# A four-network graph kernel: one edge tile in 64 moves from the gather engine to single-row transfers issued by SyncE

## The diff under test

One tile of every 64 (tile numbers 63, 127, ... 767, twelve in each pass, 72 in all) is no longer gathered by POOL. SP fetches it with 128 transfers of one row each. The row number is a value in one of SP's registers; registers are loaded from a list in SBUF, 32 at a time. Two ring slots are kept for these tiles, number 63 and a new number 64, used in turn.

In the passes with `arrivals`, SP's work is interleaved: it passes on four arrivals, then issues 8 of the 128 rows. After the last 8 it waits until all 128 have landed, and only then signals the tile and goes on to the next. In PASS_L2 SP issues the rows without passing arrivals on. SP gets eight short loads at the start for the lists; VectorE gets two memsets, three more instructions on the slot list (each time that `steps_of` runs), and three small ones that change the lists for the later passes. ScalarE's loop in PASS_L2 covers 128 tiles a turn and not 64.

```diff
+BY_ROW = RING - 1
+ROW_SETS, ROW_PARTS = 3, 4
+ROW_SET = ROW_PARTS * RING
+ROWS_A_QUAD = P * QUAD // RING
...
-        G = sb("G", [P, RING, W1])
+        G = sb("G", [P, RING + 1, W1])
...
+        one_by_one = sb("one_by_one", [P, ROW_SETS * P], I32)
+        rel_by_one = sb("rel_by_one", [P, ROW_SETS * P], I32)
...
-            return -(-(EF - u) // RD)
+            return len([t for t in range(u, EF, RD) if t % RING != BY_ROW])
+
+        def nth_use(t):
+
+            return t // RING if t % RD == BY_ROW % RD else t // RD
...
+            for to, name in ((one_by_one, "src"), (rel_by_one, "edge_type_16")):
+                tile = a[name][0:ROW_SETS * ROW_SET * P].rearrange("(c j t e) -> j c t e", c=ROW_SETS, j=ROW_PARTS, e=P)
+                for j in range(ROW_PARTS):
+                    sp.dma_start(to[32 * j:32 * j + 1, :].rearrange("p (c e) -> p c e", e=P), tile[j:j + 1, :, BY_ROW, :]) \
+                        .then_inc(s_ones, 16)
...
-            def arrivals(k, tiles, fetched):
-
-                def one(r, u):
-                    sp.wait_ge(s_g[u], 16 * (k * uses(u) + r + 1))
+            def row_slot_free(k, c, j):
+
+                done = k * S + (j - 2) * RING + BY_ROW + BLK
+                sp.wait_ge(s_mm, max(done, 1) + c * ROW_SET)
+
+            def row_numbers(listed, c, j, q, rows):
+                _, row = nc.values_load_multi_w_load_instructions(
+                    listed[32 * j:32 * j + 1, bass.ds(c * P + q * ROWS_A_QUAD, RD)],
+                    engines=[mybir.EngineType.SP], min_val=0, max_val=rows - 1,
+                    skip_runtime_bounds_check_because="it lies in its table as every index of a gather does")
+                return row
+
+            def fetch(k, j, q, table, row):
+                for e in range(q * ROWS_A_QUAD, (q + 1) * ROWS_A_QUAD):
+                    sp.dma_start(G[e:e + 1, BY_ROW + j % 2, 0:D], table[bass.ds(row[e % RD], 1), :]) \
+                        .then_inc(s_row[k][j % 2], 16)
+
+            def arrivals(k, tiles, fetched, table, listed):
+
+                def one(c, t):
+                    if t % RING == BY_ROW:
+                        j = t // RING
+                        sp.wait_ge(s_row[k][j % 2], 16 * P * (c * (ROW_PARTS // 2) + j // 2 + 1))
+                    else:
+                        sp.wait_ge(s_g[t % RD], 16 * (k * uses(t % RD) + c * nth_use(ROW_SET + t % RD) + nth_use(t) + 1))
                     sp.sem_inc(s_arr[k], 1)
 
-                with sp.Fori(0, FEED) as r:
-                    for u in range(RD):
-                        one(r, u)
-                for u in range(tiles - FEED * RD):
-                    if FEED * RD + u < fetched:
-                        one(FEED, u)
+                with sp.Fori(0, ROW_SETS) as c:
+                    for j in range(ROW_PARTS):
+                        for q in range(RING // QUAD):
+                            t = j * RING + q * QUAD
+                            for u in range(QUAD):
+                                if (t + u) % RING != BY_ROW:
+                                    one(c, t + u)
+                            if q == 0:
+                                row_slot_free(k, c, j)
+                            if q * ROWS_A_QUAD % RD == 0:
+                                row = row_numbers(listed, c, j, q, table.shape[0])
+                            fetch(k, j, q, table, row)
+                        one(c, j * RING + BY_ROW)
+                for t in range(ROW_SETS * ROW_SET, tiles):
+                    if t < fetched:
+                        one(ROW_SETS, t - ROW_SETS * ROW_SET)
                     else:
                         sp.sem_inc(s_arr[k], 1)
 
-            arrivals(PASS_L0, ET, EF)
+            sp.wait_ge(s_ones, 16 * 2 * ROW_PARTS)
+            sp.wait_ge(s_hst, 16 * stores(N0))
+            arrivals(PASS_L0, ET, EF, h_rows, one_by_one)
...
+            sp.sem_inc(s_list1, 1)
...
+            by_tile = by_src[0:ROW_SETS * ROW_SET * KC].rearrange("(x j t c) k -> j x t (c k)", x=ROW_SETS, j=ROW_PARTS, c=KC)
+            sp.wait_ge(s_list1, 2)
+            for j in range(ROW_PARTS):
+                sp.dma_start(rel_by_one[32 * j:32 * j + 1, :].bitcast(F32).rearrange("p (x e) -> p x e", e=P),
+                             by_tile[j:j + 1, :, BY_ROW, :]).then_inc(s_ones3, 16)
+            for q in range(2):
+                sp.wait_ge(s_ts[q], 16 * (1 + (BLK + 1 - q) // 2))
+            with sp.Fori(0, ROW_SETS) as c:
+                for j in range(ROW_PARTS):
+                    row_slot_free(PASS_L2, c, j)
+                    for q in range(RING // QUAD):
+                        if q * ROWS_A_QUAD % RD == 0:
+                            row = row_numbers(one_by_one, c, j, q, BLK * P * R)
+                        fetch(PASS_L2, j, q, t_rows, row)
...
-                    gather(G[:, t % RING, 0:D], table, ix[:, t:t + 1]).then_inc(s_g[t % RD], 16)
+                    if t % RING != BY_ROW:
+                        gather(G[:, t % RING, 0:D], table, ix[:, t:t + 1]).then_inc(s_g[t % RD], 16)
...
+            V.memset(one_by_one[:], 0)
+            V.memset(rel_by_one[:], 0)
...
+                odd = tau[at, 0:steps].bitcast(I32)
+                link(V.tensor_single_scalar(odd, to_b[at, :], 2 * RING - 1, ALU.bitwise_and))
+                link(V.tensor_single_scalar(odd, odd, RING + BY_ROW, ALU.is_equal))
                 link(V.tensor_single_scalar(to_b[at, :], to_b[at, :], RING - 1, ALU.bitwise_and))
+                link(V.tensor_tensor(to_b[at, :], to_b[at, :], odd, ALU.add))
...
+            V.scalar_tensor_tensor(one_by_one[:], one_by_one[:], float(R), rel_by_one[:], ALU.mult, ALU.add) \
+                .then_inc(s_list1, 1)
...
+            link(V.tensor_copy(rel_by_one[:], rel_by_one[:].bitcast(F32)))
+            link(V.tensor_single_scalar(rel_by_one[:], rel_by_one[:], 8, ALU.logical_shift_right))
...
+                    slot = u
+                    if u == BY_ROW:
+                        slot = BY_ROW + half
+                        act.wait_ge(s_row[PASS_L2][half], 16 * P * (i + 1))
+                    else:
+                        act.wait_ge(s_g[u % RD], 16 * (PASS_L2 * uses(u % RD) + turn * nth_use(RING + u % RD) + nth_use(u) + 1))
+            with act.Fori(0, ET // RING // 2) as i:
+                for half in range(2):
+                    attend(i, half, RING)
```

More of the change, by code:

```diff
@@ L354, in gnn_kernel @@
         s_g = [sem(f"s_g{u}") for u in range(RD)]
+        s_row = [[sem(f"s_row{k}_{q}") for q in range(2)] for k in range(3 + LAYERS)]
+        s_ones = sem("s_ones")
+        s_ones3 = sem("s_ones3")
+        s_list1 = sem("s_list1")
         s_mm = sem("s_mm")
@@ L525, in _ @@
             for l in range(LAYERS - 1):
-                arrivals(PASS_L1 + l, ET, EF)
+                for q in range(2):
+                    sp.wait_ge(s_hs[q], two_stores(q, G0 + l - 1))
+                arrivals(PASS_L1 + l, ET, EF, h_rows, one_by_one)
                 for i in range(NG):
@@ L529, in _ @@
                     sp.dma_start(group(rows_of, i), HSG[i % 2][:, 0:tiles(i), :]).then_inc(s_hs[i % 2], 16)
-            arrivals(PASS_L1 + LAYERS - 1, ET, EF)
+            for q in range(2):
+                sp.wait_ge(s_hs[q], two_stores(q, G2 - 1))
+            arrivals(PASS_L1 + LAYERS - 1, ET, EF, h_rows, one_by_one)
+            sp.sem_inc(s_list1, 1)
             t_out = t_rows.rearrange("(t p r) d -> p t (r d)", p=P, r=R)
@@ L552, in _ @@
                 .then_inc(s_rows3, 16)
+            by_tile = by_src[0:ROW_SETS * ROW_SET * KC].rearrange("(x j t c) k -> j x t (c k)", x=ROW_SETS, j=ROW_PARTS, c=KC)
[3 more added lines that the diff above has]
+                             by_tile[j:j + 1, :, BY_ROW, :]).then_inc(s_ones3, 16)
+            for q in range(2):
+                sp.wait_ge(s_ts[q], 16 * (1 + (BLK + 1 - q) // 2))
[6 more added lines that the diff above has]
+                        fetch(PASS_L2, j, q, t_rows, row)
             h_store(N2, lambda i: group(HN, i), s_hg, b("ln", N2))
-            arrivals(PASS_L3, T3, T3)
+            sp.wait_ge(s_ix, 3)
+            sp.wait_ge(s_hst, 16 * stores(N3))
+            arrivals(PASS_L3, T3, T3, h_rows, rel_by_one)
             out_of = out[0:NN_FULL * P].rearrange("(t p) d -> p t d", p=P)
@@ L697, in one_round @@
                     lists[ROW_SLOT:ROW_SLOT + 1, bass.ds(r * RD, steps)], engines=[mybir.EngineType.PE],
-                    min_val=0, max_val=RING - 1,
-                    skip_runtime_bounds_check_because="a slot is a tile's number modulo RING")
+                    min_val=0, max_val=RING,
+                    skip_runtime_bounds_check_because="a slot is a tile's number modulo RING, or RING itself")
                 _, upto = nc.values_load_multi_w_load_instructions(
@@ L1777, in _, with attend @@
             A.activation(alog[:, 1:2], alog[:, 0:1], ACT.Sigmoid, bias=ab2[:]).then_inc(s_att, 1)
-            def attend(i, n, more=0):
+            def attend(i, half, n, more=0):
```

(15 more changed lines are left out.)

3 lines of the change are left out of this document (added).

## What the kernel has to compute

```python
h = relu(layernorm(x)); x = x + (1 + eps) * h + segment_sum(h[src] * edge_weight[:, None], dst)
h = relu(layernorm(x)); x = x + gated(h)      # three rounds: m = h @ W[i]; agg = segment_sum(w * m[src], dst); GRU cell
h = relu(layernorm(x)); x = x + relu(sum over edges of alpha[rel] * (h @ w_rel[rel])[src] + ...)
h = relu(layernorm(x)); x = x + (h + mean of h over the neighbours) @ W.T + b    # edges grouped by src
```

## Baseline

| | |
|---|---|
| median of three runs | 6620.42 us (6615.54 to 6622.38) |
| the profiled execution | 6612.07 us, span 6610.3 us |
| granted TensorE clock, mean | 0.597 |
| busy: PE, DVE, ACT, POOL | 50%, 58%, 13%, 73% of the span |
| gathers into the ring | 4702 |

### Profiler output for the unedited kernel

The page is one execution under the profiler, slowest core; times in us unless marked ns, Lnnn a source line. Parts: engine busy times, 40 slices in busy tenths (PEclk is TensorE's granted clock), DMA queues, the critical chain, the costliest instruction groups (busy, mean ns, idle before and its releaser), DMA issues.

```text
span 6610.3 us, 79667 instructions
## 1 busy us (share of the span) xinstructions
PE 3327.4 (50%) x13560; PEld 2700.4 (41%) x13560; DVE 3827.1 (58%) x13360; ACT 860.0 (13%) x2167; POOL 4813.3 (73%) x5078
## 2 busy tenths in 40 slices
PE   3444446444447555555755554596454444444444
PEld 3333334333334444544444443343343333333333
DVE  6667666666666656666666664454454444444445
ACT  1000001000002111111211110143332333000000
POOL 6777776777773777777677777675777776777775
PEclk6555556555557667667767775696555555555555
DMA  5433332333331222222122222153222222222222
GB/s 143 108 106 106 108 108 75 75 74 75 74 75 50 54 53 52 53 53 53 45 52 53 52 52 53 53 211 134 53 52 52 53 53 55 53 53 53 53 53 59
DMA packets 259526, 469.64 MB, mean 71 GB/s; under 512 B 91602, under 2 KB 164531, under 8 KB 252836
## 3 DMA queue, kind: packets, MB, share of 16 engines
q0 software_dynamic: 158480, 310.78, 19.1%
q10 hardware_dynamic: 35040, 73.87, 3.7%
q1 hardware_dynamic: 65587, 80.28, 3.5%
HBM read 389.31 MB, written 77.27 MB: 71 GB/s over the span
## 4 chain that ended last, share of the span: by engine, by line
POOL 44%; DMA 22%; issue 16%; PE 13%; DVE 2%; ACT 1%; DVEq 0%; POOLq 0%; SPq 0%; ACTq 0%
POOL G L589 44%; DMA G<-h_rows,ix_src 20%; PE ps L692 13%; DMA G<-t_rows,pos 2%; PE ps L749 1%; DMA t_rows<-G 1%; ACT G L1785 0%; DVE bst L1068 0%; DVE HNA L1151 0%; ACT HG L1613 0%; POOLq L598 0%; POOL rstd L604 0%; ACT HNA L1613 0%; DVE gate L1046 0%; DMA out_x<-HS 0%
## 5 line engine op out<-in xcount | busy, mean ns | idle before, releaser
L589 POOL DMA_INDIRECT G<-h_rows,ix_src x3920 | 3740.7, 954 | 1314.3 <-issue 1035.9
L692 PE MATMUL ps<-G,M 128*128 x10000 | 2571.7, 423 | 3138.2 <-SPq L508 2476.1
L692 PEld LDWEIGHTS ps<-G,M 128*128 128x128 f32 x10000 | 2179.6, 311 | 3498.4 <-issue 3494.1
L1151 DVE TENSOR_TENSOR HNA<-HNA,ps 128x128 f32 (+1 forms) x3328 | 959.8, 288 | 1396.2 <-PE ps L692 1377.9
L1131 DVE TENSOR_SCALAR M<-irow,rel,w_l 128x128 f32<-128x128 f32 x3328 | 1216.1, 368 | 181.0 <-issue 174.4
L589 POOL DMA_INDIRECT G<-t_rows,pos x782 | 750.5, 960 | 263.4 <-issue 221.5
L1151 DVE TENSOR_TENSOR HTA<-HTA,ps 128x129 f32 x840 | 243.5, 290 | 529.1 <-PE ps L692 519.4
L1713 ACT ACTIVATE sorting<-sorting,pk 128x128 f32<-128x128 f32 x784 | 250.6, 390 | 1446.0 <-DVE sorting L1326 1443.5
L692 PE MATMUL ps<-sorting 128*128 128x128 f32 x1568 | 435.6, 374 | 1.5 <-ACT sorting L1713 1.3
L1785 ACT ACTIVATE G<-G,pk 128x128 f32<-128x128 f32 x782 | 313.3, 402 | 689.9 <-DMA G<-t_rows,pos 689.4
L1151 DVE TENSOR_TENSOR X<-X,ps 128x128 f32 x832 | 239.4, 288 | 245.8 <-PE ps L692 244.3
(11 more groups left out here) (259 smaller groups left out, 2141.1 us busy)
## 6 DMA issues: line engine op xcount, KB each, us to landing
G<-h_rows,ix_src POOLq DMA_INDIRECT x3920, 2.5
t_rows<-G SPq DMA_DIRECT2D x49, 1024.0 KB, 4.4
HTA<-in_edge_attr_n ACTq DMA_DIRECT2D x50, 500.0 KB
HTA<-in_edge_attr ACTq DMA_DIRECT2D x50, 500.0 KB
sorting<-q_flat ACTq DMA_DIRECT2D x98, 196.0 KB, 3.3
G<-t_rows,pos POOLq DMA_INDIRECT x782, 2.6
h_rows<-HNA SPq DMA_DIRECT2D x24, 256.0 KB, 2.3
h_rows<-HG SPq DMA_DIRECT2D x24, 256.0 KB, 2.3
```

Of the source, the lines that this page charges most:

```text
L589: return nc.gpsimd.indirect_dma_start(to, None, table, bass.IndirectOffsetOnAxis(ap=ix, axis=0))
L692: return nc.tensor.matmul(dst, lhsT, rhs, start=start, stop=stop, skip_group_check=True)
L1151: V.tensor_tensor(to, to, ps[:, u % SLOTS, 0:n], ALU.add).then_inc(s_add, 1)
```

## Timing with the edit

The kernel now needs 1.0% less time.

The changed kernel took 6552.6 us (median, 6548.8 to 6555.6) beside 6621.4 for the kernel before on the same chip: a ratio of 0.9897, with an interval from 0.988 to 0.9914. That is 69 us less, where 88 were forecast. It is faster, as forecast, and inside the stated range of 6518 to 6745 us, but above the 6520 to 6545 us that the forecast itself covered. Profiled it took 6555.6 us, with a span of 6553.8.

A forecast was written before the change was run, and what follows sets the result against it. The prediction took POOL's gathers to bound all six passes, with SP's new work fitting beside them. 6612.1 - 90.6 + 2.9 = 6524.4 us profiled, 8.3 more for the median, stated as 6532 us; range 6518 to 6745.

The forecast's parts named there:

- what is removed: Twelve POOL gathers in each of six passes, at that pass's pace: 90.6 us saved.
- SP fits: SP's serial work for 64 tiles takes 76.9 us against POOL's 78.8, 1.9 us to spare; forecast's chance 0.62.
- the last landing: SP's wait per 64 tiles until the last row has landed, after its issue: 1.9 us.
- signs that it named for being right: Row transfers 0.27 to 0.29 us, 64 tiles 78.8, gathers 1.25 apart with 0.3 waits, first gather near 55.4.
- those for being wrong: Gathers waiting for SP's arrivals, a row above 0.49 us, last landing well over 2, or POOL waiting for TensorE.
- the two terms: Gathers removed, 90.6 us saved, and extra VectorE work at the start, 2.9 us added.
- SP's eight loads: Short list loads at the start, some 3.2 us, covered before stores that already wait for ScalarE: no cost.
- d: Time of one single-row transfer on SP's queue: 0.275 us, ends 0.27 and 0.44; with 0.20 beside it, a row 0.475.
- P: SP's time for 64 tiles, 128 rows plus 16.1 us of other work: forecast 76.9 us.
- The rule that each us above POOL's time costs 12 us a pass: Each us of SP's 64-tile time above POOL's costs 36 us in passes 1, 2, 6 and 24 in 3, 4.
- The late tile: Tile 63 comes 3.8 plus 1.9 us after tile 62; POOL's 20 us of ring covers it.
- the rival in which POOL waits: Late TensorE stops POOL at each of 72 tiles; at 2 us each 144 us, 6676 us; chance 0.03.

The follow-up runs named there:

- nobody fetches the tile: Changed kernel, but SP issues no rows or register loads and signals the 64th tile at once, its data left out: 6525.5 us, ratio 0.9867.
- two more transfers: Changed kernel plus two 64-byte transfers into a spare tile behind each eight rows, in passes with arrivals: 6564.7 us, ratio 0.9932.
- SP busy, no transfers: Kernel without any rows, 64th tile's data left out, plus 48 unawaited SP signals behind each four arrivals: 6538.0 us, ratio 0.9889.
- rows behind single arrivals: Changed kernel with 2 or 3 rows behind each arrival, not 8 behind four (PASS_L2 unchanged): 6533.2 us, ratio 0.988; repeated on another chip, 6543.4, 0.9878.
- the changed kernel's second run: Changed kernel unaltered, run again for a second profile: 6544.0 us beside 6613.1 for the kernel before, ratio 0.9897.
- the tile late, nothing else: Kernel without any rows, 64th tile's data left out, plus 70 unawaited SP signals before that tile is signalled: 6528.7 us, ratio 0.9875.
- fine grain and early: Changed kernel with 2 or 3 rows behind each single arrival, all issued by the 57th tile of 64: 6533.1 us, ratio 0.9889.
- the rows earlier: Changed kernel with 9 or 10 rows behind each of the first 14 groups of four arrivals, none behind the last two: 6539.6 us, ratio 0.9893.
- one more transfer: Changed kernel plus one 64-byte transfer into a spare tile behind each eight rows, in passes with arrivals: 6538.2 us, ratio 0.9893.
- all gathers and the rows too: Changed kernel, but POOL gathers all 64 tiles and SP's rows go to a slot nobody reads: 6631.8 us, ratio 1.003.

## Review

### Why the prediction was right, and by what it was off

The account of who bounds the kernel, what is removed and where SP's time goes was right, and so was the sign of the outcome. That SP fits was partly luck: the row was priced too dear, the last landing and the arrivals too cheap. The forecast was 20 us too low for want of a term. Of the signs that it named for being right, the row (0.225 us, not 0.27 to 0.29), the 78.8 us for 64 tiles (80 in the first PASS_L1) and the gathers 1.25 us apart (1.27 there) did not come; of those for being wrong, one did, a landing of the last row well over 2 us, in PASS_L0.

**What is removed, and the start: right.** Without the rows the kernel gains 88 us; the two terms gave 90.6 - 2.9 = 87.7. The agreement to the microsecond is chance: the interval is 10 us, and the first PASS_L1, which should lose 15 us, is only 9.6 shorter in that kernel's trace (970.0 us from its first gather to its last, 979.6 before). The first gather starts at 55.8 us, forecast 55.4: it moved by 3.3 us, and POOL's first wait for VectorE grew from 1.11 to 3.56. SP's eight loads cost nothing, as said: POOL's row behind that wait starts 3.6 us later than before, and nothing is added from there to the first gather.

**SP's time for 64 tiles: the mechanism right, the row too dear.** d is 0.225 us and not 0.275, so the single row lies well below the transfer of 125 partitions and the end of 0.27 that the prediction took for the floor. The rest of a row is 0.18, so a row is 0.41 and not 0.475, and a load of 32 registers 2.03 and not 2.31. An arrival is dearer, 0.07 us from one signal to the next where nothing is waited for, and not 0.05. The spare time can be read off. In the stretch of PASS_L0 SP waited 88.7 us for arrivals in 850, some 8 us in 64 tiles; in the first PASS_L1 133.3 in 900, some 12.

```profile
SPq L551 <- DMA G<-h_rows,ix_src: 88.7, 78, 4.4
SPq L551 <- DMA G<-h_rows: 28.8, 10, 5.1
```

```profile
SPq L551 <- DMA G<-h_rows,ix_src: 133.3, 161, 2.7
SPq L551 <- DMA G<-h_rows: 15.6, 12, 1.9
```

P is then 79.2 - 8.3 = 71 us in PASS_L0 and 80 - 12 = 68 in the next, where 76.9 were forecast. Two more transfers per eight rows confirm it: they follow each other at 0.32 us (the profile shows no register instruction ahead of these, which is why my 0.408 for them was too much), so 32 cost 10.2 us; 71 + 10.2 = 81.2 is the turn of 81.5 read above, and 68 + 10.2 = 78 still fits in the other passes. The rule that each us above POOL's time costs 12 us a pass held as well, 28 us worked out and 28.7 found. One constant was low: the last landing in PASS_L0 is 2.9 us, 28.8 / 10, not 1.9. At the prediction's row of 0.475 PASS_L0 would have been at P = 71 + 128 x 0.067 = 79.6 us, at the bound. The margin of 1.9 us that the prediction had was none there; it was the cheaper row that kept SP from being the bound, and nothing shown before the change said that it would be cheaper. That is luck. In PASS_L2 SP isn't near a bound either: it waited 132.8 us in 11 turns for the slot, 12 us each.

```profile
SPq L532 <- PE ps L769: 132.8, 11, 23.3
```

**The step that failed: "SP fits" was taken to mean that SP costs nothing.** The sum had no term for arrivals that are passed on late while SP still keeps up on average. It costs 9 to 13 us with signals in place of rows, and spreading the same rows behind single arrivals gives 10 to 12 back. The trace shows where it is paid. POOL's gathers in 850 us of the first PASS_L1: before, without the rows, in the changed kernel, and in fine grain.

```profile
L589 POOL DMA_INDIRECT G<-h_rows,ix_src x679 | 644.1, 949 | 206.9 <-issue 179.2 <-PE ps L692 18.0 <-SPq L508 9.8
```

```profile
L650 POOL DMA_INDIRECT G<-h_rows,ix_src x675 | 644.5, 955 | 205.8 <-issue 177.5 <-PE ps L754 14.6 <-SPq L548 13.7
```

```profile
L665 POOL DMA_INDIRECT G<-h_rows,ix_src x669 | 647.5, 968 | 204.0 <-issue 186.0 <-SPq L551 10.1 <-PE ps L769 7.9
```

```profile
L671 POOL DMA_INDIRECT G<-h_rows,ix_src x675 | 645.1, 956 | 205.9 <-issue 178.4 <-PE ps L775 15.3 <-SPq L561 12.2
```

POOL's idle time per gather is the same 0.305 us in all four; the instruction itself grows from 949 to 968 ns on average. Of this, 6 ns are there without any row, and 12 more come with the rows and go with the fine grain. 12 ns on 770 gathers are 9 us in this pass. The rest of the cost is spread thin: between the traces of the changed kernel's second run and the kernel without rows, on the same chip, are 16.4 us, of which the first PASS_L1 has 8.8, the two passes behind it 2.3 and 1.5, and the three stretches between these four passes together 3.5.

The traces also show which gathers grow. Not all do: the median is 944 to 947 ns in every run. In this pass VectorE works out places for another edge order beside its steps, in 98 turns that each end in a CAST of 128 x 8 numbers. Where that CAST starts 0.78 to 1.18 us behind the start of a gather, the gather ends when the CAST does. One such case, where the gather runs from 1235.40 to 1236.66 us and the CAST from 1236.46 to 1236.65:

```profile
1234.14 0.95 POOL L665 DMA_INDIRECT G<-h_rows,ix_src  x1 [0.31 <-issue]
...
1235.40 1.26 POOL L665 DMA_INDIRECT G<-h_rows,ix_src  x1 [0.30 <-issue]
...
1236.46 0.19 DVE L1402 CAST pos<-pos_f 128x8 int32<-128x8 f32 x1
```

In the changed kernel 45 of the 98 CASTs start in that stretch of a gather, and these gathers take 1157 ns on average; the gathers in which a CAST starts earlier, 46, take 946. By run, for the first PASS_L1 (casts in that stretch, what the gathers that end within 0.015 us of a CAST's end take above 0.945 us each, and the time from the first gather to the end of the last):

| kernel | casts of 98 | us added | the pass, us |
|---|---|---|---|
| before (782 gathers) | 7 | 0.7 | 979.6 |
| nobody fetches the tile | 5 | 1.2 | 970.0 |
| the tile late, nothing else | 20 | 4.3 | 969.7 |
| rows behind single arrivals, two runs | 23, 20 | 4.0, 3.7 | 970.2, 972.1 |
| fine grain and early | 28 | 5.3 | 971.1 |
| the rows earlier | 31 | 6.0 | 972.8 |
| one more transfer | 29 | 5.2 | 973.7 |
| SP busy, no transfers | 49 | 9.4 | 975.8 |
| changed, two runs | 45, 39 | 9.6, 8.4 | 978.9, 978.8 |
| two more transfers | 41 | 9.3 | 976.9 |
| all gathers and the rows too (782 gathers) | 43 | 9.1 | 992.2 |

Spread evenly over a gather's 1.25 us, 98 x 0.4 / 1.25 = 31 would fall there. With arrivals passed on at once, 7 and 5 do. The reading that fits is that VectorE's steps then follow the gathers at a nearly fixed distance, and that late arrivals move the steps, and with them the CASTs, while POOL's gathers keep their beat. A helper's lateness would so reach an engine that never waits for it. It would also say why the cost doesn't grow with the size of the bursts (the rows earlier and one more transfer have bigger ones than the changed kernel, and lose less in this pass): what counts is where the CASTs fall. A difference of 3 ns in the median of all gathers between runs, 2.3 us a pass, stands beside it. No experiment moved or removed the CAST by itself: that gathers end with it is seen in every trace, that SP's lateness puts it there is argued from the counts.

**The late tile: nearly right.** It was forecast to be covered. Alone it cost 4 us by the medians, in an interval of 10, and POOL never waited for TensorE more than 0.3 us in the changed kernel, so the rival in which POOL waits is out. **The traffic:** with the fine grain 7 to 9 us are left, in which the rest of the lateness is contained, and signals without transfers leave 6 of the 19. No run isolates the traffic, and part of it may be noise.

**The page of the Trainium skill.** The prediction weighed "DMA: Bandwidth & Descriptors" (section "Why a DMA increments its semaphore by 16 and not by 1"). That a single row uses one DMA engine agrees with the trace: SP's queue has 18504 packets more than before for 9216 rows, two a row, and 4.77 MB more, some 512 bytes a row.

```profile
q1 hardware_dynamic: 65587, 80.28, 3.5%
```

```profile
q1 hardware_dynamic: 84091, 85.05, 3.8%
```

The step from there to the price is the prediction's own: that an issue is cheaper with few engines fits 0.225 us for one row against 0.27 and 0.28 for 125 and 106 partitions, but its 0.27 to 0.28 for a single row was too much. The page's table of cycles, an estimate of 0.427 us a transfer, does not agree: the trace has about half of that, in a run of thousands.

### What to carry to other kernels

An engine that passes signals on and gets other work must not only fit its work into the time; the grain matters too. Put the new work behind every signal in small pieces: the same 128 transfers cost 19 us in eights and 7 to 9 in twos and threes. And look for the cost of a lagging helper at the end of a pass, not in the waits of the engine that runs ahead: a deep ring hides the lag until nothing is left to overlap it with. When an instruction's mean duration grows by a little and its median doesn't, look for the few that grew, and for what on another engine ends with them.

### What the runs showed of the hardware

- A transfer of one row of 512 bytes, its address in a register, occupies SP's queue for 0.225 us, and the pitch with its register instruction (37 ns) and move (29 ns) is 0.41 us. One of 64 bytes without the register instruction has a pitch of 0.32. The trace of before had no such transfer under 0.268.
- 128 such rows for each 64 tiles hardly change the pace of the gathers by traffic: with all rows in fine grain, the first PASS_L1 has 715 and 713 gathers in 900 us in two runs, and 715 with no rows.
- SP waited 2.9 us for the landing of a last row in the pass in which the DMA share is 0.40, and 1.3 (15.6 / 12) at a share of 0.31.
- An indirect gather on POOL takes 0.945 us, and up to 1.33 when a CAST of VectorE starts in its last part: it then ends with the CAST. In the changed kernel's first PASS_L1 the 45 gathers with a CAST that starts 0.78 to 1.18 us behind their start take 1.157 us on average. POOL's waits stay the same, and the mean over the pass moves from 949 to 968 ns.
